# Gated memory of a two-layer decoder: token blocks of 64 instead of 128, gates computed in rows, the context centred as it comes in

## The diff under test

- The exponents, the key by query products and the weighing are made in blocks of 64 by 64: each tile of 128 tokens is two sequences, on partitions 0 to 63 and 64 to 127, and only each sequence with itself is computed. `dm` and `cm` are half as wide.
- The mask has no product of its own in the loop: 16 further rows of each quarter's maxima hold it, and `minus_pick` picks them along with the maximum.
- The gates are made in rows (head and tile down the partitions, tokens along): gate weights of 32 columns are the stationary operand, for four column groups. Running sums and maxima are both scans on VectorE, and what is needed by token is turned back.
- GpSimd subtracts each head's mean from the context as it stores it in `cv`, and VectorE no longer centres the result.

```diff
 def gate_products
-                for t in range(T):
-                    o = pg[:, (g % 4 * T + t) * 2 * NH:(g % 4 * T + t + 1) * 2 * NH]
-                    pe.matmul(o, qt[:, toks(g, t)], gate_w[:, 0, :], start=True, stop=False)
-                    last = pe.matmul(o, ct[:, toks(g, t)], gate_w[:, 1, :], start=False, stop=True)
+                pe.matmul(p_in[:, :], later_row[:, :], later[:, :], start=True, stop=False, skip_group_check=True)
+                for k, rows_of in ((0, qt), (1, ct)):
+                    for gate, o in ((0, p_in), (1, p_forget)):
+                        for j in range(4):
+                            last = pe.matmul(o[j * DH:(j + 1) * DH, :], gate_w[:, k, gate, :],
+                                             rows_of[:, (q * 4 + j) * GT:(q * 4 + j + 1) * GT],
+                                             start=(k == 0 and gate == 1), stop=(k == 1), skip_group_check=True)
...
+            def turn_back(q):
+                pe.wait_ge(s["msum_done"], q + 1)
+                for k, rows_of in ((0, u), (1, msum)):
+                    for t in range(T):
+                        o = p_in[:, k * 4 * TH:(k + 1) * 4 * TH].rearrange("p (g t h) -> p t g h", g=4, t=T)[:, t]
+                        last = pe.matmul(o, rows_of[:, t * P:(t + 1) * P], back_pick[:, :], start=True, stop=True)
+                last.then_inc(s["turned_back"], 1)
...
 def exponents
-                pe.matmul(bank_a[:, n % 2], ident_b[:, :], mask[:, :], start=True, stop=False)
                 for t in range(T):
-                    k = t * NH + h
-                    last = pe.matmul(bank_a[:, n % 2, t * P:(t + 1) * P], minus_pick[:, k * P:(k + 1) * P],
-                                     mt_b[:, g * P:(g + 1) * P], start=False, stop=(t == T - 1))
+                    for q in range(2):
+                        at = g // 4 * GT + t * P + q * S
+                        last = pe.matmul(bank_a[q * S:(q + 1) * S, n % 2, t * S:(t + 1) * S],
+                                         minus_pick[:, k * S:(k + 1) * S], mt_b[:, at:at + S], start=True, stop=True)
...
 def products
-                        last = pe.matmul(product_bank(k)[:, t * P:(t + 1) * P], ct[rows, toks(g, t)], qt[rows, toks(g, t)],
-                                         start=True, stop=True)
+                        for q in range(2):
+                            tok = slice((g * T + t) * P + q * S, (g * T + t) * P + (q + 1) * S)
+                            last = pe.matmul(product_bank(k)[q * S:(q + 1) * S, t * S:(t + 1) * S], ct[rows, tok],
+                                             qt[rows, tok], start=True, stop=True)
...
 def weigh
-                    last = pe.matmul(sums_bank(t // 2)[:, at:at + DH + 1], cm[:, n % 3, t * P:(t + 1) * P],
-                                     cv[:, g, t, h, :], start=True, stop=True)
+                    for q in range(2):
+                        seq = slice(q * S, (q + 1) * S)
+                        last = pe.matmul(sums_bank(t // 2)[seq, at:at + DH + 1], cm[seq, n % 3, t * S:(t + 1) * S],
+                                         cv[seq, g, t, h, :], start=True, stop=True)
...
 GpSimd, for each group ahead of the loop
-                pool.tensor_copy(cv[:, g].rearrange("p t h d -> p (t h) d")[:, :, 0:DH],
-                                 c_in[:, g % NC].rearrange("p t (h d) -> p (t h) d", h=NH)).then_inc(s["c_copied"], 1)
+                heads = c_in[:, g % NC].rearrange("p t (h d) -> p (t h) d", h=NH)
+                half = DH // 2
+                pool.tensor_tensor(c_sum[:, g % 2, :, 0:half], heads[:, :, 0:half], heads[:, :, half:DH], ALU.add)
+                pool.drain()
+                while half > 1:
+                    half //= 2
+                    pool.tensor_tensor(c_sum[:, g % 2, :, 0:half], c_sum[:, g % 2, :, 0:half], c_sum[:, g % 2, :, half:2 * half], ALU.add)
+                    pool.drain()
+                pool.tensor_scalar(c_sum[:, g % 2, :, 0], c_sum[:, g % 2, :, 0], 1.0 / DH, None, ALU.mult)
+                pool.drain()
+                pool.tensor_tensor(cv[:, g].rearrange("p t h d -> p (t h) d")[:, :, 0:DH], heads,
+                                   c_sum[:, g % 2, :, 0:1].broadcast_to((P, TH, DH)),
+                                   ALU.subtract).then_inc(s["c_copied"], 1)
...
 VectorE (log_forget, input_minus_sum and sums_of_maxima are gone)
+            def maxima(q):
                 dve.wait_ge(s["log_done"], q + 1)
+                dve.scalar_tensor_tensor(soft[:, :], forget[:, :], 0.0, soft[:, :], ALU.min, ALU.subtract)
+                dve.drain()
+                dve.tensor_tensor_scan(cs[:, :], keep[:, :], soft[:, :], 0.0, ALU.mult, ALU.add)
+                dve.drain()
+                dve.scalar_tensor_tensor(u[:, :], p_in[:, :], gate_b[:, 0:1], cs[:, :], ALU.add, ALU.subtract)
+                dve.drain()
+                dve.tensor_tensor_scan(mt[:, :], reset[:, :], u[:, :], 0.0, ALU.add, ALU.max)
+                dve.drain()
+                dve.tensor_tensor(msum[:, :], cs[:, :], mt[:, :], ALU.add)
+                dve.drain().then_inc(s["msum_done"], 1)
...
-            def centre(g):
-                dve.tensor_reduce(msq[:, g % 2], hb[:, g % 2], AX.X, ALU.add)
-                dve.drain()
-                dve.tensor_scalar(msq[:, g % 2], msq[:, g % 2], 1.0 / DH, None, ALU.mult)
-                dve.drain()
-                dve.tensor_tensor(hb[:, g % 2], hb[:, g % 2], each(msq[:, g % 2]), ALU.subtract)
-                dve.drain().then_inc(s["centred"], 1)
```

More of the change, by code:

```diff
@@ L531, in phase_mlstm @@
     with Phase(nc, tag) as ph:
-        gate_w = ph.sb("gate_w", [D, 3, 2 * NH])
-        gate_b = ph.sb("gate_b", [P, T * 2 * NH])
+        gate_w = ph.sb("gate_w", [D, 3, 2, DH])
+        gate_b = ph.sb("gate_b", [P, 2])
         norm_w = ph.sb("norm_w", [P, D])
[L535 to L538, removed]
+        later = ph.sb("later", [S, GT], BF16)
+        later_row = ph.sb("later_row", [S, P], BF16)
+        minus_pick = ph.sb("minus_pick", [P, TH * S], BF16)
         back_pick = ph.sb("back_pick", [P, TH])
@@ L548, in phase_mlstm @@
         ct = ph.sb("ct", [D, TOK])
[L549 to L554, removed]
+        forget = ph.sb("forget", [P, GT])
+        soft = ph.sb("soft", [P, GT])
+        cs = ph.sb("cs", [P, GT])
+        u = ph.sb("u", [P, GT])
+        u_tok = ph.sb("u_tok", [P, G, T, NH])
+        keep = ph.sb("keep", [P, GT])
         reset = ph.sb("reset", [P, GT])
@@ L559, in phase_mlstm @@
         mt_b = ph.sb("mt_b", [P, G * P], BF16)
-        msum = ph.sb("msum", [P, QC])
+        msum = ph.sb("msum", [P, GT])
+        c_sum = ph.sb("c_sum", [P, 2, TH, DH // 2])
         floor = ph.sb("floor", [P, G, TH])
-        dm = ph.sb("dm", [P, 2, GT])
-        cm = ph.sb("cm", [P, 3, GT])
+        dm = ph.sb("dm", [P, 2, T * S])
+        cm = ph.sb("cm", [P, 3, T * S])
         den = ph.sb("den", [P, TH])
@@ L583, in phase_mlstm @@
         block = ph.block()
-        n_loads = 9
+        n_loads = 8
         def toks(g, t):
@@ L590, in product_bank @@
         def product_bank(h):
-            return (bank_b if h < 2 else bank_c)[:, h % 2]
+            return (bank_b if h < 2 else bank_c)[:, h % 2, 0:T * S]
         def sums_bank(b):
-            return (pg if b == 0 else pu)[:, :]
+            return (p_in if b == 0 else p_forget)[:, :]
         @block.sync
         def _(sp):
[L600 to L603, removed]
+            for to, frm in ((gate_w[:, :, :, :], w["gate_w"]), (gate_b[:, :], w["gate_b"]),
+                            (norm_w[:, :], w["norm_w"]), (later[:, :], w["later"]), (later_row[:, :], w["later_row"]),
+                            (minus_pick[:, :], w["minus_pick"]), (back_pick[:, :], w["back_pick"]),
+                            (part_of[:, :], w["part_of"])):
                 sp.dma_start(to, frm).then_inc(s["w_loaded"], 16)
@@ L685, in running_sums @@
[L685 to L701, removed]
-                                     start=True, stop=True)
-                last.then_inc(s["mt_ready"], 1)
+            def gate_products(q):
+                pe.wait_ge(s["q_kept"], 4 * q + 4)
+                pe.wait_ge(s["c_kept"], 4 * q + 4)
+                if q:
+                    pe.wait_ge(s["floor_done"], q)
+                pe.matmul(p_in[:, :], later_row[:, :], later[:, :], start=True, stop=False, skip_group_check=True)
[5 more added lines that the diff above has]
+                                             start=(k == 0 and gate == 1), stop=(k == 1), skip_group_check=True)
+                last.then_inc(s["gates_in"], 1)
@@ L739, in weigh @@
                     else:
-                        pe.wait_ge(s["msum_done"], NQ)
+                        pe.wait_ge(s["floor_done"], NQ)
                 for t in range(T):
                     at = ((t % 2) * NH + h) * (DH + 1)
-                    last = pe.matmul(sums_bank(t // 2)[:, at:at + DH + 1], cm[:, n % 3, t * P:(t + 1) * P],
```

(135 more changed lines are left out.)

32 lines of the change are left out of this document (12 added, 20 removed).

## The computation

```python
x = x + _L0_xattn_ref(_layernorm(x), ctx_1024, ctx_1024, ...)   # q, k, v

def _mlstm_forward(q, k, v, ig_kernel, ig_bias, fg_kernel, fg_bias, outnorm_weight):
    gate_input = jnp.concatenate([q, k, v], axis=-1)
    igate = gate_input @ ig_kernel + ig_bias          # 4 heads, so 4 columns
    fgate = gate_input @ fg_kernel + fg_bias
    ...
    log_fg = jax.nn.log_sigmoid(fg)
    cums = jnp.concatenate([jnp.zeros(...), jnp.cumsum(log_fg, axis=-1)], axis=-1)
    fg_mat = cums[..., :, None] - cums[..., None, :]
    fg_mat = jnp.where(mask, fg_mat, -jnp.inf)[..., 1:, 1:]   # lower triangle
    log_D = fg_mat + ig[..., None, :]
    max_log_D = jnp.max(log_D, axis=-1, keepdims=True)
    D = jnp.exp(log_D - max_log_D)
    qk = jnp.einsum('bnsd,bntd->bnst', qh, kh) / jnp.sqrt(jnp.float32(DH))
    C = qk * D
    normalizer = jnp.maximum(jnp.abs(C.sum(-1, keepdims=True)), jnp.exp(-max_log_D))
    h = jnp.einsum('bnst,bntd->bnsd', C / (normalizer + EPS_BACKEND), vh)
    mean, var = h.mean(-1, keepdims=True), h.var(-1, keepdims=True)
    hn = (h - mean) * jax.lax.rsqrt(var + NORM_EPS) * outnorm_weight
```

## The kernel as it stood

| | |
|---|---|
| time, median of 3 runs | 4705.87 us (4702.13 to 4707.45) |
| the profiled execution: its time / its span | 4721.25 us / 4719.4 us |
| TensorE products busy / weight loads busy | 3831.9 us (81%) / 2475.4 us (52%) |
| VectorE / ScalarE / GpSimd busy | 3472.7 (74%) / 2664.0 (56%) / 1322.7 us (28%) |
| layer 0, ahead of the loop / loop (from the span's start) | 862 to 987 us / 987 to about 1236 us |
| layer 1, ahead of the loop / loop | 3930 to 4033 us / 4033 to about 4275 us |

### Profiler output for the unedited kernel

How to read it: one execution, slowest core, us unless ns; L and a number is a source line. 1 busy time by engine, 2 the same in 40 slices (tenths; PEclk the granted TensorE clock), 3 DMA queues, 4 the chain that set the end, 5 groups by cost and what they waited for, 6 DMA issues and landing times. The chain is left out here.

```text
span 4719.4 us, 67451 instructions
## 1 busy us (share of the span) xinstructions
PE 3831.9 (81%) x20112; PEld 2475.4 (52%) x20113; DVE 3472.7 (74%) x5378; ACT 2664.0 (56%) x4967; POOL 1322.7 (28%) x996
## 2 busy tenths in 40 slices
PE   2599889799795986888888888888888876995269
PEld 1133333588565983454444444454544546884268
DVE  5799999645443435999999999999999994455733
ACT  2566667233233765776777777777777762331035
POOL 1177776313273003111101111111110102132543
PEclk9799999755577996887888878888888886555579
DMA  1000000411121220000000000000000003011222
GB/s 44 0 0 0 0 0 0 140 32 40 40 71 57 67 79 15 5 10 10 7 9 10 10 10 6 10 10 10 10 7 9 8 3 122 21 37 36 79 87 68
DMA packets 172416, 139.08 MB, mean 29 GB/s; under 512 B 21482, under 2 KB 155515, under 8 KB 171652
## 3 DMA queue, kind: packets, MB, share of 16 engines
q1 hardware_dynamic: 158308, 105.60, 7.5%
q0 software_dynamic: 13824, 29.98, 2.0%
HBM read 84.82 MB, written 51.20 MB: 29 GB/s over the span
## 5 line engine op out<-in xcount | busy, mean ns | idle before, releaser
L2214 DVE COPY_PREDICATED at_tab<-at_bit,at_tab 128x1040 f32<-128x1040 int16 (+5 forms) x384 | 837.5, 2181 | 38.6 <-issue 2.3
L478 POOL TENSOR_TENSOR sc_drive<-sc_num,sc_wx 128x1024 f32<-128x1024 f32 x128 | 452.9, 3538 | 185.9 <-DVE sc_wx L497 109.1
L1924 PE MATMUL at_at<-at_step,all_ident 128*128 128x512 f32 x512 | 264.4, 664 | 84.4 <-DVEq L2234 84.4
L1886 PE MATMUL at_pa<-at_qz,at_kf 32*128 32x512 f32 x512 | 319.2, 1008 | 11.7 <-ACT at_th L2036 5.6
L809 ACT ACTIVATE m_dm<-m_pa,m_u 128x128 f32<-128x128 f32 x512 | 146.3, 368 | 292.9 <-PE m_pa L714 292.9
L1895 PE MATMUL at_pa<-at_tri,at_th 128*128 128x128 f32 x2048 | 266.4, 288 | 51.5 <-ACTq L2045 33.6
L1895 PEld LDWEIGHTS at_pa<-at_tri,at_th 128*128 128x128 f32 x2048 | 253.5, 200 | 101.1 <-issue 61.8
L502 DVE TENSOR_TENSOR_SCAN sc_h<-sc_decay,sc_drive 128x1024 f32<-128x1024 f32 x128 | 291.9, 2280 | 6.6 <-POOL sc_drive L478 6.6
L2098 ACT ACTIVATE at_pr<-at_at,at_mx 128x128 f32<-128x128 f32 x1024 | 271.8, 416 | 30.8 <-DVEq L2204 23.9
L1826 POOL TENSOR_TENSOR at_xb<-at_x_in,at_bo 128x512 f32<-128x512 f32 x16 | 50.1, 3132 | 780.9 <-DVEq L2198 780.9
L1569 ACT ACTIVATE f_hid<-f_pf,f_ws 128x128 f32<-128x128 f32 x840 | 240.7, 369 | 45.8 <-PE f_pf L1522 45.5
(11 more groups left out here) (335 smaller groups left out, 8899.3 us busy)
## 6 DMA issues: line engine op xcount, KB each, us to landing
x<-m_x_in SPq DMA_DIRECT2D x48, 256.0 KB, 2.4
m_x_in<-x SPq DMA_DIRECT2D x48, 256.0 KB, 3.1
f_xr<-xs SPq DMA_DIRECT2D x76, 129.0 KB, 2.0
f_xr<-xs SPq DMA_DIRECT2D x140, 64.0 KB, 1.7
ys<-f_yo SPq DMA_DIRECT2D x136, 64.0 KB, 1.6
m_c_in<-in_ctx SPq DMA_DIRECT2D x32, 256.0 KB
r_x_in<-x SPq DMA_DIRECT2D x32, 256.0 KB, 2.6
W_wt<-in_l0f_cat SPq DMA_DIRECT2D x1, 4624.0 KB, 17.2
```

Source lines behind the costliest of these rows:

```text
L478: pool.tensor_tensor(drive[:, s], num[:, s], wx[:, s], ALU.mult).then_inc(drive_done, 1)
L1886: pe.matmul(pa[:, n % 2].rearrange("p (h q) -> p h q", h=HG), kf[own, c[2], tok_of(c)], qz[own, c[2], :, tok_of(c)], start=True, stop=True ...
L1924: last = pe.matmul(at[:, n * HG:(n + 1) * HG, :], const["ident"], step[:, n * HG:(n + 1) * HG, :], start=False, stop=True, skip_group_chec ...
L2214: dve.copy_predicated(tab[:, c, :, 0:n], bit[:, k % 2, :, 0:n], tab[:, c, :, 1 << k:W])
```

## A guess before measuring

The prediction took TensorE to bound the loop over heads: 4705.9 us less 95 us in the loops and 24 us ahead of them gives 4587 us, between 4515 and 4662, with a 0.89 chance of faster.

## Timing with the edit

Run time went down by 3.0%.

The changed kernel takes 4561.56 us (4556.98 to 4564.84) beside 4704.0 us (4701.66 to 4707.45) for the kernel before: a ratio of 0.9696, 95% interval 0.9679 to 0.9713, or 142 us less.

What follows compares the result with a forecast made beforehand.

Steps and rivals of the forecast that it cites:

- TensorE sets the pace: Loop over heads of the gated memory: TensorE is busy throughout at 1.2 GHz, 3.64 us a step.
- They pay only if neighbours overlap: Loop: doubled, narrower instructions gain only if neighbours in other array parts overlap; 2.9 us a step, 95 us less.
- shape changes, waits: Loop, each step: shape changes and the wait for the divide together take 0.25 us of 2.9 us.
- The attention's 49 ns: Attention's 128*32 products: about 49 ns each at a higher clock, taken as a sign that neighbours overlap.
- two durations of 0.97 us: Loop before the change: weighing costs 1.95 us a step, two calls of 0.97 us bound by weight loads.
- The rival, a floor of 98 ns for each pair: Loop: each narrow load and product pair needs about 98 ns; 33 us more, 4739 us; chance of slower 0.08.
- The wait for the divide: Loop, each step: TensorE's wait for the divide, counted with shape changes in a term of 0.25 us.
- The narrower weights and the centring gone are off the path: Loop: narrower activations and weights, and centring gone from VectorE, are off the path; no time counted.
- Ahead of the loop, 24 us: Ahead of the loop: faster gates until VectorE's scans and GpSimd's centring take over; 12 us a layer, 24 us together.
- four overlapping column groups: Gates ahead of the loop: 128 wide records take some 27 us if four column groups overlap, 55 us if two.

## Afterwards

### Why the prediction was right, and where its terms were off

**The main cause.** The change made the kernel 142 us faster (ratio 0.9696) because narrow products in different column groups of TensorE's array (the parts that write output partitions 0 to 63 and 64 to 127) run side by side. In the loop over heads, which TensorE bounded at a granted clock of 0.50 (1.2 GHz), the four kernels make a ladder, for each of the two loops: 228.8 us before; 202.4 us with the mask product left out (26.4 less); 217.2 us with the whole change, the blocks of 64 included, but all of them in one column group (14.8 more); 153.8 us as changed (63.4 less). TensorE was busy for at least 99.8 of 100 us in the first three. Two times 75 us is the gain of the loops. Halving the blocks is worth less than nothing by itself: twice the records eat what the smaller size saves. It pays by letting two parts of the array work at once. For exponents and products, 0.65 us of the 1.5 us that a step lost in one column group, the halves differed in their output partitions alone. In the weighing, 0.84 us, they differed in their input partitions too, and no run tells the two apart. Nor does one tell, for exponents and products, what it cost in the third kernel that both halves wrote the same place.

**"TensorE sets the pace": right.** It was busy for all of the loop before, and leaving the mask's product of 512 columns out took off 52 us, 0.41 us for each of 128 steps. In the sum this product stood within the exponents.

**"They pay only if neighbours overlap": right, but the terms of the three kinds of product were too large.** I took 2.9 us for a step. The trace has 153.8 / 64 = 2.40 us on average, and in the steady part a group of four steps takes 9.15 us, 2.29 us a step:

| term of a step (us) | as predicted | measured, after | blocks of 64 in one column group | full blocks, no mask |
|---|---|---|---|---|
| exponents | 0.5 | 0.35 | 0.56 | 0.5 |
| products | 0.85 | 0.54 | 0.98 | 1.0 |
| weighing | 1.3 | 1.00 | 1.84 | 1.57 |
| shape changes, waits | 0.25 | 0.40 | none seen | 0.1 |

Two terms were 0.3 us too large each. The products of a step were put at 0.85 us, 53 ns for each of 16 pairs of weight load and product, close to the 49 ns read for narrow products in the attention; they took 33 ns (32 pairs in 1.07 us). The weighing was put at 1.3 us and took 1.00. That these terms were mis-sized is the step that failed. Hence 151 us came from the loops where 95 us were forecast.

The attention's 49 ns were also said to belong to a higher clock. They do not: in the kernel before, the granted clock around those 32 records is 0.50.

```profile
core 0: us, PE busy (x) PEld busy (x) DVE busy (x) ACT busy (x) POOL busy (x), PEclk, DMA share, GB/s
2528.30:2530.20 1.90, 1.90 (x37) 1.78 (x40) 1.87 (x3) 1.71 (x6) 0.00 (x0) 0.50 0.04 9
```

So 49 ns was a figure of 1.2 GHz already, for products of 128 columns, twice as many as the key by query products now have.

The weighing of before was mis-sized as well: two durations of 0.97 us were added, but from start to start it took 1.57 us in the kernel before without the mask, since each group of loads begins before the last one ends.

The Trainium skill, page "TensorEngine Tiling (Array Packing)", section Key Properties, says that different tiles can load weights and multiply in parallel, and the ladder agrees: 63.4 us a loop for weighing, exponents and products together. The same page, section Instruction Overhead, has a cost of about 60 cycles for each product. By that rule, 50 ns at 1.2 GHz, taken for each of the 40 product records of a step, they would take 2.0 us, an estimate. They took 1.89 us with their loads (0.35 + 0.54 + 1.00), but 33 ns apiece in the key by query products, below the rule's 50: where groups overlap, the measurement decides.

**The rival, a floor of 98 ns for each pair (4739 us): wrong.** No pair in the loop is near it: 33 ns in the products, 44 ns in the exponents (8 in 0.35 us), 62 ns in the weighing (16 in 1.00 us). The 98 ns were twice the attention's 49 ns, doubled for a clock that was 1.2 GHz already.

**"The wait for the divide" in a term of 0.25 us: right in kind, too small.** The divide on VectorE releases the banks that the next weighing writes. TensorE, once quick, waits for it 18.0 us in 100. With the four steps of the normaliser left out of the divide, in all groups but the first, the kernel took 47 us less than the changed one, its loops 136 us, and that wait fell to 4.0 us: this chain is the loop's new limit.

**"The narrower weights and the centring gone are off the path": right for the loop, but the move cost something.** The new code squares one step earlier. That puts GpSimd's multiply beside VectorE's residual add, and they take 1.64 and 1.60 us in place of 1.28 and 0.69 us (the kernel before had 1.27 and 0.69). VectorE then comes late to the divide. In the changed kernel with the squaring alone put back one step later the loops were 5 us shorter each, and the kernel took 4553.25 us (0.9663 of before).

**"Ahead of the loop, 24 us": 10 to 13 us by the traces.** As changed the two stretches took 233.5 us where they had taken 246.4; in the four other runs with the same code there they took 233.0 to 236.8 us. The gates came as forecast for four overlapping column groups, 20 us a layer where 27 were said. What took back the gain is GpSimd's centring. A group there costs it about 5.2 us, its root for the normalisation (1.0 us) included, and that root stands in line behind the centring:

```profile
922.29 1.04 POOL L91 TENSOR_TENSOR m_rstd<-m_spread,all_small 128x4 f32<-128x4 f32 x1 [1.30 <-DVEq L885]
...
923.30 0.77 POOL L840 TENSOR_TENSOR m_c_sum<-m_c_in 128x256 f32<-128x256 f32 x1
...
924.22 1.67 POOL L844 TENSOR_TENSOR m_c_sum<-m_c_sum 128x128 f32<-128x128 f32 x4
...
926.04 0.29 POOL L846 TENSOR_SCALAR m_c_sum<-m_c_sum 128x16 f32<-128x16 f32 x1 [0.16 <-issue]
...
926.48 1.08 POOL L848 TENSOR_TENSOR m_cv<-m_c_in,m_c_sum 128x512 f32<-128x512 f32 x1
...
927.51 1.04 POOL L91 TENSOR_TENSOR m_rstd<-m_spread,all_small 128x4 f32<-128x4 f32 x1
```

This is the timeline of GpSimd in the kernel after: the second root starts 5.2 us behind the first. With the centring on VectorE again, the two stretches ahead of the loops were 119.8 and 102.3 us, 24 us less in all than before; as changed they are 123.8 and 109.7 us, and 127.1 and 109.7 us in the run with the squaring alone put back. So GpSimd's centring gives back 11 to 15 us. The whole kernel was 40 us faster with centring and squaring both undone (4526.26 us, 0.9616), of which the stretches of the gated memory show 22 us, 10 of them owed to the squaring. The rest stays open.

The forecast of 4587 us was 25 us high: it took 56 us too little from the loops, 11 us too much ahead of them, and the profiled executions differ by about 20 us more than the medians. So it landed within 25 us because an error of 56 us was partly offset by these two.

### What to carry to other kernels

Where 128-wide blocks are half waste, cut them so that the halves differ in column group (output partitions 0 to 63 and 64 to 127), in input partitions too where that comes by itself, and issue them next to one another. Narrower blocks in the same column group were slower than the wasteful full ones, so count the overlap, not the elements. Then look for the short chain that the slower engine had hidden (here the divide that frees the sum banks), and keep VectorE's and GpSimd's two-operand passes out of each other's time. Work moved to an idle engine is not free when something urgent stands in its queue.

### What the runs showed of the hardware

- Overlap does not need adjacent instructions. With all blocks of the first sequences issued ahead of those of the second ones, records that stood four places behind in the program still ran beside those ahead of them. That order cost 41 us, where sending all blocks to one column group cost 117 us. Column groups overlap even where both products use all 128 rows: the exponents go from 70 ns a pair in one group to 44 ns in two.
- VectorE's add of two 128x512 operands took 1.60 us beside a GpSimd pass and 0.69 us alone; a multiply that was under way when GpSimd began kept its 0.68 us. The Trainium skill, page "GPSIMD Engine Reference", section Key points, says that GpSimd shares its SBUF interfaces with VectorE and contends with its instructions that have two SBUF inputs; for the add this trace agrees.
